# Attention operands stacked by strided transfers of 16 partitions, maxima split and x summed on GpSimd, maxima turned one unit later

**Profile.** One profiled execution on the slowest core, in us unless ns is written; L12 is line 12 of the kernel. 1 busy time (PEld: TensorE's weight loads), 2 busy tenths in 40 slices (PEclk: granted clock), 3 DMA queues, 4 the chain that ended last, 5 costly groups with the idle time before them and its releaser, 6 DMA issues.

```text
span 1061.5 us, 48688 instructions
## 1 busy us (share of the span) xinstructions
PE 837.9 (79%) x18376; PEld 642.6 (61%) x18376; DVE 821.4 (77%) x5778; ACT 433.9 (41%) x2049; POOL 424.9 (40%) x2094
## 2 busy tenths in 40 slices
PE   4579999999967777777777777777777777777797
PEld 2334444443357777777777777777777777777575
DVE  5655555553059999999999999999999999999566
ACT  3234334444244444444444444444444444444331
POOL 3100000000045556555555555655555555556200
PEclk9555555555765555555555555555555555555699
DMA  4333331000000000000000000000000000000000
GB/s 145 51 51 52 52 50 33 3 3 2 1 2 4 4 4 4 4 4 4 4 5 4 4 4 4 4 4 4 4 4 4 4 5 4 4 4 4 2 11 31
DMA packets 8873, 15.68 MB, mean 15 GB/s; under 512 B 3392, under 2 KB 6270, under 8 KB 8510
## 3 DMA queue, kind: packets, MB, share of 16 engines
q1 hardware_dynamic: 7374, 11.13, 5.6%
q10 hardware_dynamic: 1264, 1.44, 0.4%
HBM read 4.62 MB, written 1.26 MB: 6 GB/s over the span
## 4 chain that ended last, share of the span: by engine, by line
DVE 57%; PE 25%; ACT 8%; issue 5%; SPq 3%; DMA 1%; POOL 0%; POOLq 0%; DVEq 0%; ACTq 0%
DVE tst L611 7%; DVE tst L615 6%; PE psum L1010 6%; PE psum L1024 6%; DVE cub L620 5%; ACT tst L447 5%; DVE base L628 5%; PE psum L995 5%; DVE u L606 4%; DVE p L631 4%; DVE gsum L600 3%; SPq L303 3%; ACT rz L429 3%; DVE q L634 2%; PE psum L1080 2%
## 5 line engine op out<-in xcount | busy, mean ns | idle before, releaser
L920 PE MATMUL psum<-tst,cpl_parts 128*128 128x8 bf16 x12288 | 411.9, 169 | 156.2 <-ACT tst L447 155.8
L920 PEld LDWEIGHTS psum<-tst,cpl_parts 128*128 128x128 bf16 x12288 | 370.6, 104 | 189.6 <-ACT tst L447 188.4
L904 PE MATMUL psum<-hst,whh_parts 128*128 128x24 bf16 (+2 forms) x4608 | 158.7, 174 | 7.5 <-DVE hst L596 2.7
L806 DVE TENSOR_REDUCE mx<-psum 128x2 f32<-128x512 f32 x128 | 87.2, 690 | 93.6 <-PE psum L995 93.2
L904 PEld LDWEIGHTS psum<-hst,whh_parts 128*128 128x128 bf16 x4608 | 143.1, 104 | 15.5 <-ACT psum L425 3.2
L447 ACT ACTIVATE tst<-q 128x16 f32<-128x16 f32 x256 | 55.3, 216 | 177.5 <-DVE q L634 177.5
L611 DVE TENSOR_TENSOR tst<-tst 128x16 f32<-128x16 f32 x512 | 93.6, 183 | 29.1 <-ACT tst L447 19.9
L407 POOL MEMSET qs<- 64x512 f32 x1 | 0.5, 519 | 267.2 <-ACT ks L545 267.2
L615 DVE TENSOR_TENSOR tst<-tst 128x16 f32<-128x16 f32 x512 | 99.7, 195 | 0.1
L995 PE MATMUL psum<-ks,qs 51*128 51x256 bf16 x256 | 79.6, 416 | 13.3 <-DMA ks<-k_parts 12.5
L628 DVE SCALAR_TENSOR_TENSOR base<-cub,lin 128x16 f32<-128x16 f32 x512 | 85.7, 167 | 0.2
(11 more groups left out here) (172 smaller groups left out, 1576.8 us busy)
## 6 DMA issues: line engine op xcount, KB each, us to landing
qs<-q_parts SPq DMA_DIRECT2D x96, 32.0 KB
ks<-k_parts SPq DMA_DIRECT2D x96, 32.0 KB
mask<-in_cond ACTq DMA_DIRECT2D x1, 1024.0 KB, 5.2
xn<-in_x SPq DMA_DIRECT2D x1, 1024.0 KB, 7.3
result<-qs SPq DMA_DIRECT2D x8, 128.0 KB, 1.7
whh<-in_L_cond_W_hh SPq DMA_DIRECT2D x1, 768.0 KB
q_parts<-in_L_cond_W_ih SPq DMA_DIRECT2D x1, 768.0 KB, 4.4
cpl<-in_L_cond_coupling SPq DMA_DIRECT2D x1, 256.0 KB
```

Of the source, the lines that this page charges most:

```text
L806: nc.vector.tensor_reduce(mx[:, h % 2, 2 * b:2 * b + 2], s_bank[m % 3].rearrange("p (t k) -> p t k", t=2), AX.X, ALU.max).then_inc(mx_read ...
L904: mm = nc.tensor.matmul(gh_ps[:, j, 0:g, :], whh_parts[:, w, k, P * j:P * j + P], h_up[:, 0:g, k, :], start=(w == 0 and k == 0), stop=(w = ...
L920: mm = nc.tensor.matmul(couple_ps[:, o, :], cpl_parts[:, w, k, P * o:P * o + P], t_up[:, g, k, :], start=(g == 0 and w == 0 and k == 0), s ...
```

**Old kernel.**

| | us |
|---|---|
| median of 3 runs (lowest, highest) | 1062.46 (1061.97, 1065.26) |
| the profiled execution, its own time | 1063.42 |
| its span in the profile | 1061.5 |
| busy in the span: TensorE, VectorE, ScalarE, GpSimd | 837.9, 821.4, 433.9, 424.9 |
| TensorE busy in 75 to 250 us, in each 25 us | 22.98 to 23.99 |
| VectorE busy there, in each 25 us | 12.12 to 13.67 |

**Task.**

```python
def _L0_cond_ref(x, mask, Wq, Wk, Wv, b):
    B, C, T = x.shape                       # 8, 128, 256
    H = 16; Dh = C // H                     # 8
    def proj(W):
        y = jnp.einsum('oc,bct->bto', W, x)
        return y.reshape(B, T, H, Dh).transpose(0, 2, 1, 3)
    Q, K, V = (proj(Wq), proj(Wk), proj(Wv))
    att = jnp.einsum('bhqd,bhkd->bhqk', Q, K) * (1.0 / math.sqrt(Dh)) + b[0]
    m = mask[:, None, None, :]
    att = jax.nn.softmax(att * m + (1.0 - m) * -1e30, axis=-1)
    y = jnp.einsum('bhqk,bhkd->bhqd', att, V)
    return y.transpose(0, 2, 1, 3).reshape(B, T, C).transpose(0, 2, 1)

x = x + _L0_cond_ref(...)                   # attention
x = x + _L1_cond_ref(...)                   # GRU over 128 steps
x = x + _L2_cond_ref(...)                   # RK4 over 128 steps
x = x + _L3_cond_ref(...)                   # attention with one head
```

**Change tried.** The channels of a projection's output are reordered (in the copy of `w0t`), so that a head pair's 16 rows lie eight partitions apart, and one transfer of 16 partitions (64 KB) stacks a part for both heads of a pair: 96 transfers in place of 192. The rows of `qs` and `ks` are interleaved (six part rows and two others in each eight), so the matmuls take 64 rows in place of 51 and 54. Ahead of that, four transfers of 16 partitions, 512 KB each, fill the other rows of `qs` with zeros and of `ks` with ones, SyncE waits for them, and then two (before: four) transfers of three partitions write ones, and the mask rows follow as before. The split of the maxima (now five small operations for a head) and the addition to x go from VectorE to GpSimd, with a second buffer for `ynorm`. `MAX_TURN` goes from 2 to 3, so `turn_max`, with the copy and the store behind it, comes one unit later; `max_stack` stays where it was.

```diff
@@ -31,9 +31,9 @@
 K_PART = (0, 1, 0, 1, 2, 0)
-MASK_ROW = DH * len(Q_PART)
-MAX_ROW = MASK_ROW + PARTS
-ROWS = MAX_ROW + PARTS
+ROWS = 64
+MASK_ROW = DH - 1
+MAX_ROW = DH * (DH - PARTS) + DH - 1
 HP = H // 2
@@ -42,7 +42,7 @@
 PV_BEHIND = GROUP
-MAX_TURN = 2
+MAX_TURN = 3
 STACK_TURN = 5
@@ -84,7 +84,7 @@
         vs = sb("vs", [P, B * 2, H, VCOL])
-        onesb = sb("onesb", [PARTS, B * D], BF16)
+        fill = sb("fill", [P, 2, B * D // 2], BF16)
         condb = sb("condb", [B, D])
@@ -97,7 +97,8 @@
         recip = sb("recip", [P, HALF, GROUP, 1])
-        ynorm = sb("ynorm", [P, HALF, GROUP, DH])
+        ynorm = sb("ynorm", [P, 2, HALF, GROUP, DH])
+        nmx_whole = sb("nmx_whole", [P, 2 * B])
...
@@ -279,31 +280,35 @@
-            sp.wait_ge(onesb_ready, 1)
-            src = onesb[:].unsqueeze(1).to_broadcast([PARTS, HP, B * D])
+            sp.wait_ge(fill_ready, 2)
+            for k, tile in enumerate((qs, ks)):
+                for e in range(2):
+                    at = 6 + e
+                    sp.dma_start(tile[at:P:8, :, :, :].rearrange("p h b t -> p (h b t)").rearrange("p (c n) -> p c n", c=2 * HP),
+                                 fill[at:P:8, k, :].unsqueeze(1).to_broadcast([16, 2 * HP, B * D // 2])).then_inc(rows_filled, 16)
+            sp.wait_ge(rows_filled, 4 * 16)
             for s in range(2):
-                for tile, at in ((qs, 64 * s + MASK_ROW), (ks, 64 * s + MAX_ROW)):
-                    sp.dma_start(tile[at:at + PARTS, :, :, :].rearrange("p h b t -> p h (b t)"), src).then_inc(ones_stacked, 16)
+                at = 64 * s + MASK_ROW
+                sp.dma_start(qs[at:at + 2 * DH + 1:DH, :, :, :].rearrange("p h b t -> p (h b t)").rearrange("p (c n) -> p c n", c=2 * HP),
+                             fill[at:at + 2 * DH + 1:DH, 1, :].unsqueeze(1).to_broadcast([PARTS, 2 * HP, B * D // 2])).then_inc(ones_stacked, 16)
             sp.wait_ge(maskp_ready, 1)
             sp.dma_start(mask_dram.rearrange("j b t -> b j t"), mask_parts[:]).then_inc(mask_stored, 16)
             sp.wait_ge(mask_stored, 16)
             for s in range(2):
                 at = 64 * s + MASK_ROW
                 src = mask_dram.rearrange("j b t -> j (b t)").unsqueeze(1).to_broadcast([PARTS, HP, B * D])
-                sp.dma_start(ks[at:at + PARTS, :, :, :].rearrange("p h b t -> p h (b t)"), src).then_inc(mask_stacked, 16)
+                sp.dma_start(ks[at:at + 2 * DH + 1:DH, :, :, :].rearrange("p h b t -> p h (b t)"), src).then_inc(mask_stacked, 16)
             sp.wait_ge(part3_ready, 8)
             sp.wait_ge(part2_ready, 8)
             for hp in range(HP):
-                for s in range(2):
-                    for r in range(len(Q_PART)):
-                        for which, tile, part in ((0, qs, Q_PART[r]), (1, ks, K_PART[r])):
-                            at, of = 64 * s + DH * r, DH * (2 * hp + s)
-                            sp.dma_start(tile[at:at + DH, hp, :, :].rearrange("p b t -> p (b t)"),
-                                         qk_parts[which][of:of + DH, part, :]).then_inc(qk_stacked[hp], 16)
+                for r in range(len(Q_PART)):
+                    for which, tile, part in ((0, qs, Q_PART[r]), (1, ks, K_PART[r])):
+                        sp.dma_start(tile[r:P:DH, hp, :, :].rearrange("p b t -> p (b t)"),
+                                     qk_parts[which][hp:P:DH, part, :]).then_inc(qk_stacked[hp], 16)
             for hp in range(HP):
-                sp.wait_ge(qk_stacked[hp], 24 * 16)
+                sp.wait_ge(qk_stacked[hp], 12 * 16)
             sp.dma_start(wih[:], w_ih.rearrange("(k d) j -> d k j", d=P)).then_inc(wih_loaded, 16)
@@ -386,7 +391,6 @@
                                     pattern=[[-1, P]], channel_multiplier=1).then_inc(ident_ready, 1)
-            nc.gpsimd.memset(onesb[:], 1.0).then_inc(onesb_ready, 1)
             nc.gpsimd.memset(vs[:], 1.0).then_inc(vs_filled, 1)
@@ -398,6 +402,38 @@
                 nc.gpsimd.tensor_copy(w3v[:, k, :], w3[:, 2, :]).then_inc(w3_ready, 1)
+            def split_max(h):
+                pool.wait_ge(mx_ready, B * (h + 1))
+                if h >= 2:
+                    pool.wait_ge(max_turned, h - 1)
+                nm = nmx[:, h % 2, :, :]
+                nc.gpsimd.tensor_scalar(nmx_whole[:], mx[:, h % 2, :], -1.0, None, ALU.mult).then_inc(nmx_step, 1)
+                pool.wait_ge(nmx_step, 4 * h + 1)
+                nc.gpsimd.tensor_copy(nm[:, 0, :], nmx_whole[:]).then_inc(nmx_step, 1)
+                pool.wait_ge(nmx_step, 4 * h + 2)
+                nc.gpsimd.tensor_tensor(nmx_rest[:], nmx_whole[:], nm[:, 0, :], ALU.subtract).then_inc(nmx_step, 1)
+                pool.wait_ge(nmx_step, 4 * h + 3)
+                nc.gpsimd.tensor_copy(nm[:, 1, :], nmx_rest[:]).then_inc(nmx_step, 1)
+                pool.wait_ge(nmx_step, 4 * h + 4)
+                nc.gpsimd.tensor_tensor(nm[:, 2, :], nmx_rest[:], nm[:, 1, :], ALU.subtract).then_inc(nmx_ready, 1)
+            def add_y(r):
+                h, at = r // PER_HEAD, GROUP * (r % PER_HEAD)
+                pool.wait_ge(ynorm_ready, r + 1)
+                x_g = xs[:, DH * h:DH * h + DH, :, at:at + GROUP].rearrange("p d o g -> p o g d")
+                nc.gpsimd.tensor_tensor(x_g, x_g, ynorm[:, r % 2, :, :, :], ALU.add).then_inc(x1_ready, 1)
+            pool.wait_ge(xs_ready, B // 2)
+            split_max(0)
+            split_max(1)
+            for h in range(H):
+                if h + 2 < H:
+                    split_max(h + 2)
+                for r in range(PER_HEAD * h, PER_HEAD * h + PER_HEAD):
+                    add_y(r)
@@ -507,7 +543,7 @@
                 at = 64 * (h % 2) + MAX_ROW
-                act.dma_start(qs[at:at + PARTS, h // 2, :, :].rearrange("p b t -> p (b t)"), nmx_dram[h]).then_inc(nmx_stacked[h % 2], 16)
+                act.dma_start(qs[at:at + 2 * DH + 1:DH, h // 2, :, :].rearrange("p b t -> p (b t)"), nmx_dram[h]).then_inc(nmx_stacked[h % 2], 16)
@@ -720,6 +756,8 @@
+            for k in range(2):
+                nc.vector.memset(fill[:, k, :], float(k)).then_inc(fill_ready, 1)
             dve.wait_ge(cond_loaded, 32)
@@ -735,7 +773,10 @@
             dve.wait_ge(w0t_tr, 1)
-            nc.vector.tensor_copy(w0t[:], bank[7][:, 0:3 * P].rearrange("p (k c) -> p k c", k=3)).then_inc(w0t_ready, 1)
+            for k in range(2):
+                nc.vector.tensor_copy(w0t[:, k, :].rearrange("p (s d i) -> p s d i", s=2, d=DH),
+                                      bank[7][:, P * k:P * k + P].rearrange("p (i s d) -> p s d i", s=2, d=DH)).then_inc(w0t_ready, 1)
+            nc.vector.tensor_copy(w0t[:, 2, :], bank[7][:, 2 * P:3 * P]).then_inc(w0t_ready, 1)
             dve.wait_ge(x_loaded, 16)
@@ -805,32 +846,17 @@
                                         AX.X, ALU.max).then_inc(mx_ready, 1)
-                if b == B - 1:
-                    if h >= 2:
-                        dve.wait_ge(max_turned, h - 1)
-                    dve.wait_ge(mx_ready, m + 1)
-                    nm = nmx[:, h % 2, :, :]
-                    nc.vector.tensor_scalar(nm[:, 0, :], mx[:, h % 2, :], -1.0, None, ALU.mult).then_inc(nmx_step, 1)
-                    dve.wait_ge(nmx_step, 3 * h + 1)
-                    nc.vector.scalar_tensor_tensor(nmx_rest[:], mx[:, h % 2, :], -1.0, nm[:, 0, :], ALU.mult, ALU.subtract).then_inc(nmx_step, 1)
-                    dve.wait_ge(nmx_step, 3 * h + 2)
-                    nc.vector.tensor_copy(nm[:, 1, :], nmx_rest[:]).then_inc(nmx_step, 1)
-                    dve.wait_ge(nmx_step, 3 * h + 3)
-                    nc.vector.tensor_tensor(nm[:, 2, :], nmx_rest[:], nm[:, 1, :], ALU.subtract).then_inc(nmx_ready, 1)
             def finish(r, step):
-                h, at = r // PER_HEAD, GROUP * (r % PER_HEAD)
                 if step == 0:
                     dve.wait_ge(y_turned, r + 1)
                     nc.vector.reciprocal(recip[:], y_turn[:, :, :, DH:DH + 1]).then_inc(recip_ready, 1)
                 if step == 1:
                     dve.wait_ge(recip_ready, r + 1)
-                    nc.vector.tensor_tensor(ynorm[:], y_turn[:, :, :, 0:DH], recip[:].to_broadcast([P, HALF, GROUP, DH]), ALU.mult).then_inc(ynorm_ready, 1)
-                if step == 2:
-                    dve.wait_ge(ynorm_ready, r + 1)
-                    x_g = xs[:, DH * h:DH * h + DH, :, at:at + GROUP].rearrange("p d o g -> p o g d")
-                    nc.vector.tensor_tensor(x_g, x_g, ynorm[:], ALU.add).then_inc(x1_ready, 1)
+                    if r >= 2:
+                        dve.wait_ge(x1_ready, r - 1)
+                    nc.vector.tensor_tensor(ynorm[:, r % 2, :, :, :], y_turn[:, :, :, 0:DH], recip[:].to_broadcast([P, HALF, GROUP, DH]), ALU.mult).then_inc(ynorm_ready, 1)
@@ -838,7 +864,7 @@
                 r, step = divmod(n - (GROUP - 1) - NORM, GROUP)
-                if 0 <= r < NGROUP and step < 3:
+                if 0 <= r < NGROUP and step < 2:
                     finish(r, step)
@@ -937,7 +963,7 @@
```

(14 more changed lines are left out.)

**Predicted.** TensorE was taken to set the pace in the first attention's units. 1062.5 us, minus 13 for the gaps, plus 1 for the start and 0.5 for the sum on GpSimd, gave about 1051; predicted 1050 us, range 1040 to 1061.

**Effect.** The kernel now needs 5.2% less time.

The change made the kernel faster by far more than forecast: 1007.5 us median against 1062.2 us, a ratio of 0.9477 with a 95% interval of 0.9448 to 0.9505. The profiled execution took 1006.15 us, its span is 1004.4 us. Three of its four executions took 1006.2 to 1008.4 us, the fourth, which the ratio leaves out, 1024.3 us.

What follows compares the result with a forecast made beforehand.

Steps and rivals of the forecast that it cites:

- The turn of the maxima one unit later: First attention's units: TensorE's wait for VectorE's division, 1.01 us a head, mostly closes; gain about 13 us.
- Matmuls over 64 rows: Score matmuls of the first attention: they stream the same columns as before, so no time was counted for them.
- Fills, ones and mask: At the start: four fills of about 3.8 us each and the rows behind them delay stacking from 28.75 to about 38 us.
- Half as many issues: Stacking at the start: wins back 8 us for the first pair, and the wait for the second pair falls away.
- The work moved to GpSimd: Split and sum leave VectorE: worth little by themselves; the sum ends perhaps 0.5 us later than on VectorE.
- The strongest other side: Fills at half the rate end at about 43 us, units start some 15 us later, 1064 us; slower had chance 0.08.

**Why the prediction was wrong.**

**The main cause.** Of the 57.1 us by which the profiled span fell (1061.5 to 1004.4 us), 45.7 us lie in the units of the first attention, and about 34 us of these come from TensorE's clock. In the kernel before the units ran at a granted clock of 0.50 from end to end. After the change 58 us of them, in three stretches up to 187 us, and the last 16 us ran at 1.00, where a head takes 7.94 us in place of 12.71 us. With the later turn alone the units took 11.6 us less (210.6 to 198.9 us), at 0.50 throughout; that leaves 45.7 - 11.6 = 34.1 us. They are found head by head when these two kernels are set side by side: the fourteen heads between the second turn of the maxima and the last took 146.8 us after the change in place of 175.7, and what follows the last turn 15.8 us in place of 21.0; heads wholly at the low clock took 12.71 us in both. By the heads' ratio 74 us at the high clock would be worth 74 x (12.71 / 7.94 - 1) = 44 us, an estimate; they gave less. Two of the stretches end behind a wait of 1.56 us of TensorE for ScalarE's exponential, and TensorE also waits for ScalarE in the last one; how much of the shortfall this makes was not measured.

**What made the clock rise.** It took two parts of the change. The score matmuls go over 64 rows in place of 51 and 54: with the later turn and the old rows TensorE was busy in 158.01 of 160 us and the granted clock stayed at 0.50 in all of them; with zeros in the unused rows, the 64 rows and the same later turn, the clock was 0.67 in that stretch, and the units took 169.2 us. And the head's length changed from 13.56 to 12.71 us: with 64 rows and the turn in the old unit three executions took 1047.5 to 1055.0 us, and the clock stayed at 0.50 through all turns. The gap's idle time was not what kept it low there. When the old turn was made five times over, which leaves the gap of 1.01 us and TensorE's busy time (38.98 of 42 us in both) and lengthens the head by about 0.43 us, the clock rose in five stretches. What is shown is that the rise hangs on the rows, and on something that both the later turn and the repeated turns change, the one with the idle time gone and the other with it left. The length of a head is what both have in common, once 0.85 us shorter and once 0.43 us longer.

What the length changes can be read from the traces, by the start of the 16 matmuls of `weighted` within a step of 3.41 us, the steps counted on from the changes of the clock in the same trace. With 64 rows, at the low clock and up to the last turn, this start lay 1.29 to 1.69 us into a step in which TensorE was busy throughout in 17 steps, and the clock rose at the end of all 17 (after: 65.99 us, 1.54 us into the step from 64.44 us, rise at 67.86 us). One more rise, at 204.39 us of after, followed a start at 1.05 us; other starts, and five steps with 0.12 to 0.18 us of idle time and a start at 1.67 to 1.74 us, brought none. With the turn in the old unit the starts moved by 0.09 us a head, one of the two in a head from 1.16 us (59.73 us) down to 0.04 us (222.45 us), the other from 0.42 us (65.82 us) to the edge of a step and on down to 2.71 us (228.54 us), and neither came within 1.29 to 1.69 us. With the 64 rows alone the start went from 2.76 us (92.43 us) to 1.64 us (255.15 us), and the clock rose at the end of that step, at 256.92 us. With the turn made five times it moved by 0.35 us a head and came to 1.55 us at 116.91 us; the rise is at 118.77 us. So in these traces the place in the steps sorts the rises, also where no matmuls were added. With 51 and 54 rows six such steps, with starts at 1.36 to 1.63 us and TensorE busy throughout (the start at 168.03 us of before is one), brought no rise. Why this place counts, and why only with 64 rows, no run here shows.

The kernels with the 64 rows on the old layout also started their units some 19 us later, so the rows were not changed with nothing else moved; but the four executions with the old rows and the later turn each had a mean clock of 0.552 over the span, against 0.578 to 0.599 with the 64 rows beside it, and the one traced shows no rise before 265.3 us, under the input products.

How busy TensorE has been does not sort the traces by itself. In the units the clock rose only behind matmuls without a gap (6.80 us of 6.80 ahead of the rise at 67.86 us of after), but at the start it stands at 1.00 before and after the change, though TensorE of the kernel before was busy in only 0.88 of the first 12 us. The kernel with the later turn and the old rows, at 158.01 us busy of 160, did not rise in them; the kernel with 64 rows and the repeated turns did, after 38.98 us busy of 42 at the low clock.

**Point by point.**

- *The turn of the maxima one unit later closes a gap of 1.01 us a head, about 13 us in all.* Right: alone it shortened a head by 0.85 us and the units by 11.6 us, and the kernel took 1051.3 us in place of 1062.7 us, with only 0.2 us of wait left at the low clock.
- *Matmuls over 64 rows stream the same columns, and are worth nothing.* This is the step that failed. At one clock it is true (a pair of score matmuls is 0.60 us for 54 rows and for 64), but the clock was taken as given, and with it some 34 us were put at nothing. The sum priced every unit at the low level, and its range held no case with a higher one. The profile before had a hint: the clock stood at 0.50 from 75 to 250 us, with TensorE busy in 22.98 to 23.99 of each 25 us, and rose to 0.91 in 275 to 300 us, under matmuls over 128 rows. A factor of up to two thus lay beside the sum, and nothing was said of what could release it.
- *Fills, ones and mask delay stacking to about 38 us, and the units start at 61 to 65 us, a loss of 1 us.* Wrong in size and sign: stacking began at 30.6 us and the units at 55.6 us, 7.1 us sooner. A transfer of three rows was taken to last the 3.82 us that SyncE's queue spent on its instruction, and a fill of 16 rows as long, which is 15 us for four at about 137 GB/s. But 3.82 us is the time of issuing, and 96 KB at the 31 GB/s in the rows take 3.2 us. The fills moved at 197 GB/s and took about 10 us, from 12 to 22 us. The DMA share was 0.17 with three rows (3 of 16 engines would be 0.19) and 1.07 with 16. The ones and the mask behind them then took 7 us where I had put 10.
- *Half as many issues shorten the first pair, and the wait for the second pair falls away.* Right: 12 issues, one each 0.63 us, in place of 24, one each 0.67 us, and the first steady scores follow the transposed ones without the 3.44 us of wait.
- *The work moved to GpSimd is worth little, and its sum ends 0.5 us later.* The end is right in its direction and smaller in size: the input products waited 1.00 us for the sum on GpSimd and 0.86 us before on VectorE. The worth is not settled: with both put back on VectorE the kernel took 1023.1 us, where three of four executions of the change took 1006.2 to 1008.4 us and the fourth 1024.3. A head's length at either clock did not change, so the difference comes mostly from how long the clock stayed high (10.6 us of it in the units); why it stayed longer is open.
- *The strongest other side, fills at half the rate and 1064 us*, did not come: they were faster, not slower.

**What to carry to other kernels.**

Where TensorE sets the pace and the granted clock stands at its low level, price a change at both levels, and ask what in it could move the clock, also by things that cost no time at a fixed clock: the rows of a matmul (padding 51 and 54 rows to 64 was here part of 34 us) and, as far as shown, the length of a loop's body, which sets where its matmuls fall in the steps of 3.41 us at which the clock changed here. A loop that is busy almost throughout and still sits at the low clock is a reason to try these, and a forecast for it needs a wider range on that side. For transfers of rows in SBUF, spread a transfer over 16 partitions: the rate went from 31 GB/s with three rows to 197 GB/s with 16, and the fills also moved in pieces of 2 KB where the three rows had moved in 4 KB.

**What the runs showed of the hardware.**

- A TensorE busy in 158.01 of 160 us on matmuls over 51 and 54 rows (with float32 matmuls of 16 columns between them) kept the granted clock of 0.50; a kernel with 64 rows in its score matmuls rose to 1.00 after less busy time at the low clock, 38.98 of 42 us.
- The rise depends on more than how busy TensorE is: with 64 rows, adding about 0.43 us of matmuls to each head of 13.56 us left the busy time at 38.98 of 42 us and gave five high stretches where there had been none, and 6.9 us of added work cost no time (1049.6 against 1051.6 us). The changed length of the loop's body is the likely reason, by where the matmuls then fall in the steps of the clock.
- In each of the eight traces the changes of the granted clock lie whole multiples of 3.41 us apart (stretches of 23.9, 41.0 and 27.3 us in after). With 64 rows the 17 fully busy steps in which `weighted` began at 1.29 to 1.69 us, up to the last turn, were all followed by a rise; with 51 and 54 rows none of six was.
- Most kernels with the 64 rows scatter more: the executions of one with the later turn on the old layout lay between 1024.5 and 1043.6 us, those of one with the old turn between 1067.2 and 1082.4 us, and the change with its turn in the old unit had one of 1097.5 us beside 1047.5 to 1055.0; the kernel with the old rows and the later turn lay between 1049.2 and 1051.4 us.
- At the high clock a head of mixed work fell by 1.6 times (12.71 to 7.94 us), not by two, and the wait for the division came back, 0.57 us at 69.44 us.
